# The tail of a parallel-in-time recurrence: read-out by two batches, in the rounds' own stage

**Trace summary.** The page is one execution under the profiler, slowest core; times in us unless marked ns, Lnnn a source line. Parts: engine busy times, 40 slices in busy tenths (PEclk is TensorE's granted clock), DMA queues, the critical chain, the costliest instruction groups (busy, mean ns, idle before and its releaser), DMA issues. The chain is left out here.

```text
span 2010.5 us, 33672 instructions
## 1 busy us (share of the span) xinstructions
PE 1771.5 (88%) x12569; PEld 652.6 (32%) x12569; DVE 1459.4 (73%) x3121; ACT 1092.3 (54%) x1386; POOL 644.4 (32%) x776
## 2 busy tenths in 40 slices
PE   7467889999999999999599888888888888889898
PEld 4125333333333343333333332111211211112465
DVE  5865676676666666663544689999999999994743
ACT  4302244554445454545323248888887888887432
POOL 0032445445555555532124102303402410001153
PEclk8777999999999999999799989999999999999798
DMA  4000000000000000000131101211221211220114
GB/s 137 0 1 1 1 14 31 25 23 23 24 23 23 27 30 24 33 24 23 21 113 53 63 18 70 79 45 44 76 86 44 85 65 61 84 81 7 64 33 146
DMA packets 56671, 91.78 MB, mean 46 GB/s; under 512 B 21988, under 2 KB 30564, under 8 KB 56380
## 3 DMA queue, kind: packets, MB, share of 16 engines
q1 hardware_dynamic: 54940, 85.94, 12.4%
q0 software_dynamic: 1280, 2.62, 0.5%
q10 hardware_dynamic: 288, 1.05, 0.2%
HBM read 46.23 MB, written 38.51 MB: 42 GB/s over the span
## 5 line engine op out<-in xcount | busy, mean ns | idle before, releaser
L1842 DVE TENSOR_REDUCE h_m_half<-h_ps_max 128x1 f32<-128x512 f32 x1024 | 636.1, 683 | 32.0 <-PE h_ps_max L1449 29.3
L1698 ACT ACTIVATE h_P<-h_ps_st 128x1024 f32<-128x1024 f32 x512 | 497.8, 1023 | 86.3 <-PE h_ps_st L1465 83.6
L918 PE MATMUL l_ps_st<-l_Q,l_K 64*128 64x512 f32 (+3 forms) x1536 | 309.9, 497 | 4.2 <-DMA l_Q<-l_m_row 2.0
L1078 ACT ACTIVATE l_P<-l_ps_st 128x1024 f32<-128x1024 f32 (+3 forms) x256 | 207.5, 834 | 192.4 <-PE l_ps_st L918 192.1
L1169 DVE CUSTOM_DVE_ANT_0 l_masked<-l_ps_t,l_mask 128x384 bf16<-128x384 f32 (+3 forms) x512 | 229.3, 485 | 62.7 <-PE l_ps_t L872 62.6
L1475 PE MATMUL h_ps_o<-h_P,h_V 128*9 128x512 f32 x2048 | 267.7, 595 | 0.7 <-ACT h_P L1698 0.5
L1449 PE MATMUL h_ps_max<-h_K,h_Q 48*128 48x512 bf16 x1024 | 201.1, 389 | 67.9 <-DVE h_m_half L1842 65.8
L1172 DVE TENSOR_REDUCE l_m_half<-l_ps_t 128x1 f32<-128x512 f32 x256 | 164.6, 685 | 69.7 <-PE l_ps_t L872 68.3
L1465 PE MATMUL h_ps_st<-h_Q,h_K 51*128 51x512 bf16 x1024 | 167.0, 379 | 14.2 <-ACT h_P L1698 10.5
L1449 PEld LDWEIGHTS h_ps_max<-h_K,h_Q 48*128 48x128 bf16 x1024 | 49.3, 93 | 388.9 <-DVE h_m_half L1842 374.4
L1746 POOL CAST h_m_parts<-h_m_neg 128x16 bf16<-128x16 f32 x32 | 6.3, 196 | 517.9 <-DVE h_m_neg L1806 517.9
(11 more groups left out here) (461 smaller groups left out, 2380.1 us busy)
## 6 DMA issues: line engine op xcount, KB each, us to landing
sums<-l_o SPq DMA_DIRECT2D x15, 512.0 KB, 2.7
sums<-h_o SPq DMA_DIRECT2D x15, 512.0 KB, 2.6
h_K<-k_parts SPq DMA_DIRECT2D x32, 192.0 KB
h_Q<-q_parts SPq DMA_DIRECT2D x32, 192.0 KB
y_rows<-zero SPq DMA_DIRECT2D x8, 512.0 KB, 4.9
c_W<-c_W SPq DMA_DIRECT2D x32, 128.0 KB, 2.1
c_W<-in_W SPq DMA_DIRECT2D x16, 256.0 KB, 3.8
c_back<-y_rows SPq DMA_DIRECT2D x16, 256.0 KB, 5.4
```

Of the source, the lines that this page charges most:

```text
L918: last = pe.matmul(ps_st[x % 2][:, a, 0:w], K[n // NG % 2][rows, kt * 128:(kt + 1) * 128], Q[n % NQ][rows, c, p, q0 - c * CH:q0 - c * CH + ...
L1078: act.activation(P[e % PR][:, :, 0:w], ps_st[slot["s", n, i, p] % 2][:, :, 0:w], ACT.Exp, scale=0.125).then_inc(consumed, 1)
L1698: act.activation(P[e % PR][:, :, :], ps_st[x % 2][:, :, :], ACT.Exp, scale=1.0 / 12.0).then_inc(consumed, 1)
L1842: dve.tensor_reduce(m_half[:, half, 2 * p + a, qt:qt + 1], ps_max[:, t % NB, :], AX.X, ALU.max, negate=True)\
```

**Starting point.**

| what | value |
| --- | --- |
| time, median of three | 2012.71 us |
| the profiled execution: time, and its span | 2012.31 us, 2010.5 us |
| TensorE's granted clock over the span, mean | 0.955 |
| VectorE, TensorE, ScalarE, GpSimd busy | 1459.4, 1771.5, 1092.3, 644.4 us |
| start of the first round's tanh | 75.25 us |
| start of the first read-out product | 112.08 us |
| start of the next stage's first product | 144.87 us |

**Reference program.**

```python
def step(h, xt):
    h = jnp.tanh(xt @ A + h)
    yt = h @ C.T + Dp * xt
    return (h, yt)
...
_, ys = jax.lax.scan(step, h0, jnp.transpose(x_conv, (1, 0, 2)))
x_s4 = jnp.transpose(ys, (1, 0, 2))
y = jax.nn.sigmoid(z) * x_s4
return y @ W_out + b_out
...
x = x + ga * _L0_attn_ref(h, ...)
```

**Patch.** The read-out moves into the stage of the rounds and takes its PSUM tiles from those of the projections and the drive, with one bank more (`ps_last`). Its groups are now (batches of one parity, channel half m) with both time halves in each. TensorE runs products of the identity with itself, which nobody reads, after each of the first five tanh (18 each) and after the transpose (6). In the last round the maximum of the squared residual comes ahead of the first scan, its second reduction and the comparison ahead of the second scan. TensorE waits for `corrected` and for `resolved`, which ScalarE sets behind the branch.

```diff
--- before.py
+++ after.py
@@ -347,6 +347,11 @@
             failed = ctx.enter_context(nc.sbuf_tensor("failed", [1, 1], mybir.dt.int32))
             ps = [ctx.enter_context(nc.psum_tensor(f"ps_in{i}", [128, T], F32)) for i in range(3)]
             u = ctx.enter_context(nc.psum_tensor("u", [128, CH], F32))
+            ps_last = ctx.enter_context(nc.psum_tensor("ps_last", [128, CH], F32))
+            ps_y = [ps[1 + e // 2][:, (e % 2) * CH:(e % 2 + 1) * CH] for e in range(4)]
+            ps_o = [ps[0][:, 0:CH], ps[0][:, CH:T], u[:, :], ps_last[:, :]]
+            GROUP = [[(b, c) for c in range(2) for b in (odd, odd + 2)] for odd in range(2)]
+            ORDER = (1, 0, 2, 3)
             loaded, padded, projected, evacuated, tapped, convolved, driven, stepped = [
                 semaphore(nc, ctx, "ssm_" + x) for x in
                 ("loaded", "padded", "projected", "evacuated", "tapped", "convolved", "driven", "stepped")]
@@ -354,7 +359,9 @@
                 semaphore(nc, ctx, "newton_" + x) for x in
                 ("started", "added", "tanh", "squared", "residual", "sloped", "scanned", "crossed", "corrected")]
             judged, worst_turned = semaphore(nc, ctx, "newton_judged"), semaphore(nc, ctx, "newton_turned")
-            scaled = semaphore(nc, ctx, "ssm_scaled")
+            scaled, resolved = semaphore(nc, ctx, "ssm_scaled"), semaphore(nc, ctx, "ssm_resolved")
+            read, skipped, gated_first, gated, out_ready, joined = [
+                semaphore(nc, ctx, f"ssm_{x}") for x in ("read", "skipped", "gated_first", "gated", "out", "joined")]
             block = ctx.enter_context(nc.Block())
@@ -377,6 +384,14 @@
                 pool.memset(CT_sb[:, :, :], 0.0)
                 pool.drain().then_inc(padded, 1)
 
+                for odd in range(2):
+                    for m in range(2):
+                        for e in range(1, 4):
+                            b, c = GROUP[odd][e]
+                            pool.wait_ge(skipped, 4 * (2 * odd + m) + e)
+                            pool.tensor_tensor(xconv[:, m, batch(b, c)], xconv[:, m, batch(b, c)], sz[:, m, batch(b, c)],
+                                               ALU.mult).then_inc(gated, 1)
+
             @block.tensor
             def _(pe):
                 def drive(b):
@@ -390,6 +405,10 @@
                                              start=(odd == 0 and m == 0), stop=(odd == 1 and m == 1))
                     last.then_inc(driven, 1)
 
+                def idle_products(count):
+                    for _ in range(count):
+                        pe.matmul(ps_last[:, 0:128], S.ident[:, :], S.ident[:, :], start=True, stop=True)
+
@@ -402,8 +421,44 @@
                         drive(b - 2)
                 drive(B - 2)
                 drive(B - 1)
+                pe.wait_ge(evacuated, 4 * B)
+                for i in range(ROUNDS - 1):
+                    pe.wait_ge(tanh_done, i + 1)
+                    idle_products(18)
                 pe.wait_ge(judged, 2)
                 pe.transpose(ps[0][0:1, 0:128], worst[:, 0:1], S.ident[:, :]).then_inc(worst_turned, 1)
+                idle_products(6)
+
+                def outputs(odd, m):
+                    if odd or m:
+                        pe.wait_ge(skipped, 4 * (2 * odd + m))
+                    for e, (b, c) in enumerate(GROUP[odd]):
+                        pe.matmul(ps_y[e], CT_sb[block_of(b, c), odd, m * 128:(m + 1) * 128],
+                                  hs[block_of(b, c), 1:1 + CH], start=True, stop=True).then_inc(read, 1)
+
+                def project(odd, m):
+                    for k, e in enumerate(ORDER):
+                        b, c = GROUP[odd][e]
+                        if e:
+                            pe.wait_ge(gated, 3 * (2 * odd + m) + e)
+                        else:
+                            pe.wait_ge(gated_first, 2 * odd + m + 1)
+                        if odd and m == 0:
+                            pe.wait_ge(joined, k + 1)
+                        last = pe.matmul(ps_o[e], Wout_sb[:, m, :], xconv[:, m, batch(b, c)], start=(m == 0), stop=(m == 1))
+                        if m:
+                            last.then_inc(out_ready, 1)
+
+                pe.wait_ge(corrected, ROUNDS - 1)
+                pe.wait_ge(resolved, 1)
+                outputs(0, 0)
+                outputs(0, 1)
+                project(0, 0)
+                outputs(1, 0)
+                project(0, 1)
+                outputs(1, 1)
+                project(1, 0)
+                project(1, 1)
@@ -444,7 +499,8 @@
                             act.wait_ge(stepped, i * STEPS + (CH + j + 2))
                             act.activation(hs[SECOND_HALF, bass.ds(i * STEPS + (j + 1), 1)], u[SECOND_HALF, bass.ds(i * STEPS + j, 1)], ACT.Tanh,
                                            bias=hs[SECOND_HALF, bass.ds(i * STEPS + j, 1)]).then_inc(stepped, 1)
-                act.drain()
+                    act.wait_ge(stepped, 2 * CH + 2)
+                act.drain().then_inc(resolved, 1)
@@ -490,98 +546,53 @@
                     dve.wait_ge(squared, i + 1)
                     dve.tensor_scalar(slope[:, :], slope[:, :], -1.0, 1.0, ALU.mult, ALU.add).then_inc(sloped, 1)
                     to, by = (d, r) if i else (hs, f)
+                    if i == ROUNDS - 1:
+                        dve.wait_ge(judged, 1)
+                        dve.tensor_reduce(worst[:, 0:1], v[:, :], AX.X, ALU.max).then_inc(judged, 1)
                     dve.wait_ge(sloped, i + 1)
                     if i:
                         dve.wait_ge(residual, i)
                     dve.tensor_tensor_scan(to[FIRST_HALF, 1:1 + CH], slope[FIRST_HALF, :], by[FIRST_HALF, :], 0.0,
                                            ALU.mult, ALU.add).then_inc(scanned, 1)
                     if i == ROUNDS - 1:
-                        dve.wait_ge(judged, 1)
-                        dve.tensor_reduce(worst[:, 0:1], v[:, :], AX.X, ALU.max).then_inc(judged, 1)
+                        dve.wait_ge(worst_turned, 1)
+                        dve.tensor_reduce(worst[0:1, 1:2], ps[0][0:1, 0:128], AX.X, ALU.max).then_inc(judged, 1)
                     dve.wait_ge(scanned, 2 * i + 1)
                     dve.tensor_copy(to[SECOND_HALF, 0:1], to[FIRST_HALF, CH:CH + 1]).then_inc(crossed, 1)
+                    if i == ROUNDS - 1:
+                        dve.wait_ge(judged, 3)
+                        dve.tensor_scalar(failed[:, :], worst[0:1, 1:2], TOLERANCE ** 2, None, ALU.is_gt).then_inc(judged, 1)
                     dve.wait_ge(crossed, i + 1)
                     dve.tensor_tensor_scan(to[SECOND_HALF, 1:1 + CH], slope[SECOND_HALF, :], by[SECOND_HALF, :], to[SECOND_HALF, 0:1],
                                            ALU.mult, ALU.add).then_inc(scanned, 1)
                     if i < ROUNDS - 1:
                         dve.wait_ge(scanned, 2 * i + 2)
-                dve.wait_ge(worst_turned, 1)
-                dve.tensor_reduce(worst[0:1, 1:2], ps[0][0:1, 0:128], AX.X, ALU.max).then_inc(judged, 1)
-                dve.wait_ge(judged, 3)
-                dve.tensor_scalar(failed[:, :], worst[0:1, 1:2], TOLERANCE ** 2, None, ALU.is_gt).then_inc(judged, 1)
                 dve.wait_ge(scanned, 2 * ROUNDS)
                 dve.tensor_tensor(hs[:, :], hs[:, :], d[:, :], ALU.add).then_inc(corrected, 1)
 
-        with stage(nc) as ctx:
-            ps_y = [ctx.enter_context(nc.psum_tensor(f"ps_y{b}", [128, CH], F32)) for b in range(B)]
-            ps_o = [ctx.enter_context(nc.psum_tensor(f"ps_o{b}", [128, CH], F32)) for b in range(B)]
...
+                def skip(odd, m):
+                    for e in (1, 2, 3, 0):
+                        b, c = GROUP[odd][e]
+                        dve.wait_ge(read, 4 * (2 * odd + m) + e + 1)
                         dve.scalar_tensor_tensor(out=xconv[:, m, batch(b, c)], in0=xconv[:, m, batch(b, c)], scalar=S.vec("Dp", m),
-                                                 in1=ps_y[b][:, :], op0=ALU.mult, op1=ALU.add).then_inc(skipped, 1)
-                    dve.wait_ge(skipped, B * (2 * c + m + 1))
-                    dve.tensor_tensor(xconv[:, m, batch(0, c)], xconv[:, m, batch(0, c)], sz[:, m, batch(0, c)], ALU.mult).then_inc(gated_first, 1)
-
-                def add(c):
-                    for k, b in enumerate(ORDER):
-                        dve.wait_ge(out_ready, B * c + k + 1)
-                        dve.scalar_tensor_tensor(out=S.xT[:, batch(b, c)], in0=ps_o[b][:, :], scalar=S.mod[:, 0, 2, b:b + 1],
-                                                 in1=S.xT[:, batch(b, c)], op0=ALU.mult, op1=ALU.add).then_inc(added, 1)
+                                                 in1=ps_y[e], op0=ALU.mult, op1=ALU.add).then_inc(skipped, 1)
+                    b, c = GROUP[odd][0]
+                    dve.wait_ge(skipped, 4 * (2 * odd + m + 1))
```

(29 more changed lines are left out.)

**Predicted.** The prediction took the serial chain at the recurrence's tail, on through TensorE's and VectorE's alternating read-out, to bound the kernel. It summed 1.7 + 3.6 + 2.1 - 0.3 = 7.1 us saved, so about 2005.5 us, range 2000.5 to 2011.0.

**After the run.** The edit hardly moved the run time (-0.36%).

The changed kernel took 2006.04 us, the median of five runs (2004.1 to 2007.82), beside 2013.98 us for the kernel before (five runs, the three of the earlier table among them); the ratio is 0.9964 with a 95% interval of 0.9953 to 0.9974. The profiled execution took 2006.21 us, with a span of 2004.5 us and a mean granted clock of 0.964.

What follows compares the result with a forecast made beforehand.

Steps and rivals of the forecast that it cites:

- one priced at 5.7: Early read-out groups and a projection: unread products hold TensorE's clock high, saving 3.6 us and another 2.1 us.
- The start of the read-out: From verdict to first read-out product: earlier verdict and no stage boundary save 1.7 us, against about 0.3 us added.
- The step that failed: Read-out: unread products hold the clock high, so two groups save 1.8 us each and a projection another 2.1.
- 2.1 us more for a projection: Projection of eight products: at a clock held high it goes from 5.83 to about 3.7 us.
- The row blocks: Read-out groups: products on four different row blocks may overlap even at a low clock; no separate size or chance given.
- the two terms: Read-out: a clock held high by unread products, and overlap on four row blocks; both together could save 11 us.
- a sum of 11 us: Read-out: the saving possible if the held clock and the row-block overlap both came.
- The slower case: Rounds: 18 unread products overrun a low-clock round and delay the verdict's transpose; 2017 us, chance of slower 0.05.

**Why the time was met, and the mechanism was not.**

The main cause of the outcome is the regrouping of the read-out products. With the new groups alone in the kernel before, the stretch from the first read-out product to the next stage fell from 32.79 to 27.86 us, as far as with the whole change (27.88 us), and the kernel took 2007.82 us beside 2012.12 us; with the old groups put back into the changed kernel the stretch went to 32.32 us. In the old groups the four products stood two by two on blocks of 32 partitions, and two passes were under way at once; in the new ones each product has its own block, and four are. A single pass lasts as long as before (874 ns in the median), but a group takes 2.09 us in place of 3.79 at the half clock, and 1.14 in place of 1.99 at the full one. VectorE begins to add the skip terms at the end of a group, so the two early groups gave back 1.7 us each. At the end of the third another 1.7 us were won: 0.85 by the group itself and 0.9 by the projection ahead of it (from 5.75 to 4.87 us up to the next group), in which the clock had risen sooner. The fourth group is hidden behind VectorE's additions to the residual stream.

The Trainium skill's page "TensorE: Matmul & The Clock Gate", in Part 3 on packing small matmuls, has products on distinct row groups run concurrently and gives 3.07 times for four of them with 32 rows and 512 columns. The trace agrees in kind; the gain of a group was 1.81 and 1.75 times here, in float32 of two passes, against groups that stood on two row blocks and already ran two passes at a time.

The prediction of 2005.5 us was met within 0.6 us by the median, but its sum was filled wrongly, and the nearness is in part luck: a cause that brought 4.9 us came in the place of one priced at 5.7. From the first tanh to the next stage 6.46 us were saved, where the sum had 7.1; the medians differ by 7.9 us, and the rest is not found in this stretch.

- The start of the read-out, estimated at 1.7 us sooner from an earlier verdict (1 us) and a missing stage boundary (0.7 us), less 0.3 us because the maximum of the squared residual now waits for ScalarE's square: right. It was 1.55 us in the profile of the change and 1.9 in two variants of it (with the old groups, and without unread products). The verdict came 1.15 us sooner, with the wait for the square in it: VectorE waited 0.30 us there, ahead of all that leads to the verdict. The way from the verdict to the first product became shorter by about 0.7 us over all kernels, and by 0.40 in the profile of the change.
- The step that failed: "The unread products are to hold it high. Two groups then save 1.8 us each", with 2.1 us more for a projection, 5.7 us in all by the clock. The products did hold the full clock in the rounds (1.00 where it had been 0.50), but it fell at about 106.6 us, before the branch was through, and the first read-out groups ran at 0.50 as before. Without any unread product the changed kernel took 2003.83 us, and from first tanh to next stage 63.14 us beside 63.16: no gain of theirs shows, in stretches that vary by some 0.3 us.
- The row blocks stood in the prediction as an alternative that would hold even at a low clock, read from a stage whose 32-row products took less than half the time per column of the read-out's. That was the cause; it brought 4.9 us where the clock was to bring 5.7. Taking the two terms as rivals for the same wait, and not as a sum of 11 us, kept the number near.
- The clock rose earlier in the read-out, 9.5 us after its first product in place of 14.6, and this is part of the 4.9 us (the 0.9 us of the projection, where 2.1 were forecast). It came with the groups: 10.1 us without unread products and 9.7 us with the new groups alone in the kernel before, but 13.3 us with the old groups and the unread products. That it is because TensorE waits less between the groups is argued, not tried.
- The slower case, a queue of unread products in front of the transpose, did not come. In the first rounds, while the clock was still rising, two sets of 18 did run together without a break (9.72 us), but later a set took 4.29 us at the full clock, in rounds of 5.27 us, and the transpose began 0.05 us behind the maximum. Its price was also summed wrongly: 6 us more than before is about 2019 us and not 2017.

How far a held clock could go was tried with 20 unread products in place of 6 behind the transpose. The first group then ran at the full clock (1.14 us), the stretch from the first product fell to 26.42 us, but the first product came 0.95 us later, and the clock fell again in the second group, after TensorE's wait for the skips: 0.5 us net, and the time, 2002.38 us, has an interval that overlaps that of the change.

**What to carry to other kernels.**

When a product uses only 32 of the 128 rows, count the row blocks on which the products of one group stand: four blocks in place of two shortened each group here by nearly half, for a change of grouping alone. Whether the order inside a group matters was not tried; the old groups were issued two by two on a block and still ran two at a time. Filling an idle TensorE with unread work can pay only where the clock is still high when work on the path arrives; read the granted clock at that product, not in the stretch that was filled. And where one wait has two possible cures, price the wait once, then undo each cure alone.

**What the runs showed of the hardware.**

Products of 32 rows on different row blocks ran side by side: two passes at once in the old groups, four in the new ones, each with the same 874 ns in the median.

The clock fell while TensorE was working: in the changed kernel it went to 0.50 at about 106.6 us (the window from 106.5 to 107 us has 0.63, the half microsecond ahead of it 1.00), 1.1 us into a stretch of products, after 3.8 us without any ahead of the transpose. With 20 products there it was low from 106 to 108 us and full again by 109, with TensorE busy from 104.9 us until the read-out. That the gap ahead of the transpose brought these falls is read from their order; no run took the gap away.
